# Cross-attention scores of a decoder layer: float32 products on lanes of 32 rows in place of stacked bf16 parts, with the floor as a fourth key chunk

## The chip, the cores and the metric

One Trainium2 chip, the kernel on 8 cores of it. Each core computes 2 of the 16 sequences; no core waits for another. The metric is the device time in microseconds of the slowest core. The median of three runs of the kernel before is 130.19 us.

## What is computed

A decoder layer with post-normalization, 16 sequences of 112 tokens of 256 features, all in float32:

```python
x = layernorm(x + self_attention(x))        # one head, causal; (att @ v + v) normed, then @ Wfc + bfc
x = layernorm(x + cross_attention(x, ctx))  # 16 heads of 16, 375 context rows of 192 features
x = layernorm(x + ffn(x))                   # gate, up and down with blockwise FP4 quantization of x, h and the weights

# cross-attention
q, k, v = (query @ Wq + bq), (ctx @ Wk + bk), (ctx @ Wv + bv)     # each split into 16 heads of 16
attn = clip(einsum('bhqd,bhkd->bhqk', q, k) * 0.25, -1e4, 1e4)
attn = softmax(attn)
attn = where(any(isnan(attn)), 1 / 375, attn)                     # over the whole batch
out = einsum('bhqk,bhkd->bqhd', attn, v) @ Wo + bo
```

## The kernel before, in words

The code is written engine by engine, with semaphores by hand: the order of the work is the order of the calls in each engine's block, and nothing plans it. A core holds both its sequences (b = 0, 1; T = 224 tokens). The stages:

1. *Loads.* SyncE (SP, from L244) issues all loads in one order: xT, Wqk, Wv, the columns of biases, xWkv, the transposed context ctxT, w_gate, then the rest, and last the scan. The scan is the whole input of all cores in 13 pieces of 968 columns, whose upper halves TensorE sums (`scan_values`, 16 products of 64 columns a piece) so that a NaN anywhere is found. Its pieces use rooms that come free late, such as the tiles of the probabilities.
2. *Self-attention and layer norms.* TensorE from L359, ScalarE from L719, VectorE from L944. VectorE has `scales_of(0, 0, 1, 2)` (the block maxima of w_gate, waiting for its DMA) between the row maxima of the self-attention and its output `hs`. The reciprocal square roots are GpSimd's (`root`).
3. *Keys, values, queries.* `keys(b, m)` are two products of 375 columns each for each of 2 blocks m of 128 features; `values(b)` are 6 products of 256 columns; `mean(b)` the mean value row for the NaN case. The features of a head are spread so that block m and partition group give head and feature. Each key and query is split into three bf16 parts whose sum is the float32 value: high on ScalarE (L708, L742), the rest on VectorE (`keys_left` L936, L991), middle on ScalarE or VectorE (L712, L994), low on GpSimd or VectorE (`split_keys` L1233, L996).
4. *Stacking.* SP copies the parts with DMAs into `kst` (6 for each sequence, L269) and `qst` (6 for both, L280): 96 rows hold the six products high*high, high*mid, high*low, mid*high, mid*mid, low*high of a head's 16 features, so that one bf16 product over 96 rows gives a score of nearly float32 precision.
5. *Scores and maxima.* `scores(b, pair)` (L465) are two products of 375 columns into two of the banks 0 to 3; VectorE reads each pair's maxima (`maxima`, L1005). A bank pair is written again when the maxima of two pairs earlier are done. `shifts_high`/`shifts_low` (L1010 to L1026) clamp the maxima and split them into three bf16 parts; `floors` (ScalarE, L765) takes the exponential of the clamped maximum minus 10000, the value that the clip at -10000 gives. `turn_maxima` (L475) transposes both; `maxima_kept` (L767) copies them out; SP copies the shift parts into three more rows of `qst` (L286), and the floor through DRAM into `floor_b` on 125 partitions (L287, L293).
6. *Turned scores.* `scores_turned(b, g)` (L486), g = 3 i + c for 4 heads i and key chunk c of 125: four bf16 products of 112 columns over 99 rows into bank 4 or 5. ScalarE takes the exponential with its sum (`weights`, L782); VectorE clips with the floor (`clip`, L1034).
7. *Products with the values.* `heads_of(b, i)` (L500): 12 products of 112 columns, each onto a lane of 32 output partitions; then transposes, division, NaN replacement, output projection.
8. *FFN.* In between, all three weight matrices are quantized: block scales (VectorE `scales_of`), division (GpSimd `weight_grid`), magnitudes (ScalarE `magnitude`), rounding (VectorE `weight_round(0)` L906, L886 and L887; GpSimd `weight_round(1)`, `(2)`), rescaling (GpSimd `weight_out`), transposes (TensorE `turn_gate_up`, `turn_down`) and copies out (ScalarE `gate_up_kept`, `down_kept`). After the attention the FFN follows, in halves of 352 columns, and the last layer norm.

A semaphore wait stands at the head of an instruction and holds back all that is queued behind it on its engine. TensorE also has `keep_warm(n, bank)`: products without use, of 512 columns in bf16, in places where it would idle: 6 between the end of fc and the queries, 12 before the first scores, 5 between the pairs 1 and 5 of sequence 0, and more behind the cross-attention.

The order on TensorE around the cross-attention is L579 to L693, ScalarE's L817 to L842, VectorE's L1121 to L1159.

Of the kernel before, what the change touches and what calls it, by code (L numbers as in the profile page):

```python
# [6 lines left out]
F32 = mybir.dt.float32  # L7
BF16 = mybir.dt.bfloat16
# [20 lines left out]
TERMS = [(0, 3), (1, 2), (2, 1)]  # L29
ROWS = HD * sum(n for _, n in TERMS)  # L30
SHIFT = 3
# [8 lines left out]
TWO_ONES = 1.0 + 0x3F80 * 2.0 ** -23  # L40
# [23 lines left out]
def decoder_layer(nc, x_own, xT_in, ctxT_in, scan_in, Wqk, Wv, Wfc, columns_in, rows_in, xWq, xWkv, xWo,  # L64
                  w_gate, w_up, w_down, out):
    ctx = ExitStack()
    with ctx:
# [12 lines left out]
        clampc, silu_table = sb("clampc", [N, 1]), sb("silu_table", [N, 1])  # L80
# [6 lines left out]
        xwq, xwo = (sb(n, [128, DK, D]) for n in ("xwq", "xwo"))  # L87
        xwkv = sb("xwkv", [CK, 2, 2, D])
        xwk, xwv = xwkv[:, 0], xwkv[:, 1]
        columns = sb("columns", [128, 5 * DK])  # L90
        bqT, bkT, bvT, gammaT, betaT = (columns[:, i * DK:(i + 1) * DK] for i in range(5))
# [30 lines left out]
        kparts_words = [sb(f"kparts{b}", [128, 3 * DK * NK // 2]) for b in range(NB)]  # L122
        kparts = [w[:].bitcast(BF16).rearrange("p (t m k) -> p t m k", t=3, m=DK) for w in kparts_words]
        krest_words = [sb(f"krest{b}", [128, DK * NK]) for b in range(NB)]
        krest = [w[:].rearrange("p (m k) -> p m k", m=DK) for w in krest_words]
        qparts, qrest = sb("qparts", [128, 3, DK, T], BF16), hT
        kst_words = [sb(f"kst{b}", [ROWS + SHIFT, H * NK // 2]) for b in range(NB)]
        kst = [w[:].bitcast(BF16).rearrange("p (h k) -> p h k", k=NK) for w in kst_words]
        qst_both = sb("qst", [ROWS + SHIFT, H, NB, N], BF16)
        qst = [qst_both[:, :, b, :] for b in range(NB)]  # L130
# [3 lines left out]
        nmx = [sb(f"nmx{b}", [N, 2, 3, HH]) for b in range(NB)]  # L134
        mparts = [sb(f"mparts{b}", [N, 2, 3, HH], BF16) for b in range(NB)]
        floor = [sb(f"floor{b}", [N, 2, HH]) for b in range(NB)]
        mrow = [sb(f"mrow{i}", [3 * HH, N], BF16) for i in range(2 * NB)]
        floorT = [sb(f"floorT{i}", [HH, N]) for i in range(2 * NB)]
# [12 lines left out]
        fx = [w[0:N, 0:2 * D].rearrange("p (i d) -> p i d", i=2) for w in kparts_words]  # L151
# [60 lines left out]
        def turned_weight_bank(done):  # L212
            return bank[4 + done] if done < 3 else bank[7] if done < 6 else bank[2 + done % 2]
# [1170 lines left out]
```

## Time and profile before

| what | us |
|---|---|
| median of 3 runs | 130.19 (128.68 to 131.74) |
| the profiled execution, its own time | 130.69 |
| its span on core 2, the slowest | 128.9 |
| spans of the other cores | 119.7 to 128.1 |
| busy: TensorE / VectorE / GpSimd / ScalarE | 100.4 / 92.7 / 60.2 / 46.1 |

The span runs from the first to the last instruction of a core; the execution's own time is 1.8 us longer. Busy time of TensorE is modelled from the pipeline, and two neighbouring records overlap by the fill of the pipeline. A float32 matrix product has two records and a bf16 product or a transpose one. Names of tiles are as in the code; `warm` in a pair of names stands for the constant of `keep_warm` and of the scan.

### The profile page before, as it was taken

The numbers are of one execution on the slowest core, as the hardware profiler recorded it, in microseconds if no ns is written. First come the engines' busy times: TensorE is split into PE (matmuls) and PEld (weight loads), VectorE is DVE, ScalarE is ACT, GpSimd is POOL, SyncE is SP. The second block draws the span as 40 slices with busy tenths as digits, with TensorE's granted clock in tenths as the row PEclk, the third lists the DMA queues.
The fourth block names the chain that finished last, engine by engine and source line by source line (L and its number), as shares of the span: only waits on it lengthen the run. The fifth ranks groups of instructions, "written<-read, shape, count | busy, mean of one in ns | idle before, by whom it ended". The sixth has DMA issues, their size and how long they took to land.

```text
span 128.9 us, 2202 instructions; the slowest of 8 cores (119.7 to 128.9 us)
## 1 busy us (share of the span) xinstructions
PE 100.4 (78%) x835; PEld 70.7 (55%) x835; DVE 92.7 (72%) x167; ACT 46.1 (36%) x125; POOL 60.2 (47%) x85
## 2 busy tenths in 40 slices
PE   5639989399999502995996289995999899999950
PEld 2139846168696101674895177874867455557430
DVE  5840689997989900889984964949784769999741
ACT  3001061262286000045681243885675223242400
POOL 7200032975259599999999995000002121222031
PEclk9995999958999975569999955999689999999999
DMA  4999999999999999700026159312100000000011
GB/s 125 226 211 247 256 364 377 296 158 161 201 195 247 214 227 342 284 22 0 8 86 213 31 93 297 122 60 94 50 0 5 0 0 0 0 0 3 0 36 36
DMA packets 7342, 17.02 MB, mean 132 GB/s; under 512 B 1072, under 2 KB 3728, under 8 KB 7332
## 3 DMA queue, kind: packets, MB, share of 16 engines
q1 hardware_dynamic: 7332, 16.89, 51.4%
q8 instruction: 6, 0.10, 0.4%
q14 instruction: 4, 0.03, 0.1%
HBM read 13.63 MB, written 0.24 MB: 108 GB/s over the span
## 4 chain that ended last, share of the span: by engine, by line
DMA 33%; DVE 25%; PE 23%; issue 6%; SPq 6%; ACT 3%; POOL 2%; POOLq 0%; DVEq 0%
PE ps L302 19%; DMA floor_b<-floor_rows 10%; DMA raw<-in_w_gate 10%; DMA qst<-qparts 8%; DMA floor_rows<-floorT 5%; PE ps L305 4%; SPq L280 2%; DVE raw L884 2%; DVE fsc L878 2%; DVE raw L886 2%; DVE raw L887 1%; DVE hs L932 1%; DVE prob L1034 1%; DVE wsc L895 1%; DVE fsc L882 1%
## 5 line engine op out<-in xcount | busy, mean ns | idle before, releaser
L1005 DVE TENSOR_REDUCE nmx<-ps 112x2 f32<-112x750 f32 x16 | 14.6, 932 | 8.9 <-PE ps L302 8.7
L782 ACT ACTIVATE prob<-ps 125x448 f32<-125x448 f32 x24 | 12.9, 542 | 10.8 <-PE ps L302 10.7
L1034 DVE SCALAR_TENSOR_TENSOR prob<-prob,floor_b 125x1344 f32<-125x1344 f32 x8 | 12.4, 1555 | 5.6 <-DMA floor_b<-floor_rows 5.1
L302 PE MATMUL ps<-warm 128*128 128x512 bf16 (+1 forms) x47 | 15.0, 437 | 1.8 <-DVE warm L942 1.4
L302 PE MATMUL ps<-kst,qst 96*112 96x375 bf16 x32 | 9.6, 402 | 7.2 <-DMA qst<-qparts 7.2
L302 PE MATMUL ps<-qst,kst 99*125 99x112 bf16 x96 | 10.4, 243 | 2.2 <-DMA qst<-mrow 1.2
L1226 POOL TENSOR_SCALAR rstd<-mv 112x1 f32<-112x1 f32 x4 | 0.9, 222 | 24.0 <-DVE mv L926 24.0
L1254 POOL TENSOR_TENSOR wt<-raw,wsc 128x352 f32<-128x352 f32 x12 | 9.7, 842 | 3.7 <-DVE wsc L903 3.6
L302 PEld LDWEIGHTS ps<-qst,kst 99*125 99x125 bf16 x96 | 8.6, 155 | 3.6 <-ACT prob L782 1.9
L1243 POOL TENSOR_TENSOR raw<-wt,wsc 128x352 f32<-128x352 f32 x12 | 9.6, 832 | 1.7 <-DVE wt L887 1.6
L302 PEld LDWEIGHTS ps<-kst,qst 96*112 96x112 bf16 x32 | 4.2, 159 | 8.8 <-issue 7.7
L302 PEld LDWEIGHTS ps<-warm 128*128 128x128 bf16 x47 | 5.1, 112 | 6.1 <-issue 2.1
L1217 POOL TENSOR_TENSOR x1s<-x_nat,rows 112x512 f32<-112x512 f32 x1 | 1.3, 1267 | 14.1 <-DMA x_nat<-in_x_own 14.1
L302 PE MATMUL ps<-prob,vx 125*32 125x112 f32 x192 | 7.4, 307 | 0.0
L302 PE MATMUL ps<-xT,wqk 128*128 128x224 f32 x16 | 5.0, 491 | 3.1 <-DMA wqk<-in_Wqk 3.1
L698 ACT COPY wgT<-ps 128x512 f32<-128x512 f32 (+1 forms) x3 | 1.7, 550 | 14.6 <-PE ps L305 14.6
L302 PEld LDWEIGHTS ps<-xT,wqk 128*128 128x128 f32 x16 | 4.3, 274 | 4.3 <-DMA wqk<-in_Wqk 4.0
L305 PE MATMUL ps<-ident,raw 128*128 128x128 f32 (+1 forms) x34 | 6.6, 329 | 0.0
L1273 POOL TENSOR_TENSOR wt<-wdT,wt 128x352 f32<-128x352 f32 x4 | 6.3, 1606 | 0.1
L302 PEld LDWEIGHTS ps<-prob,vx 125*32 125x32 f32 x192 | 5.5, 128 | 1.2 <-issue 1.0
L302 PE MATMUL ps<-wdT,krest 128*112 128x256 f32 (+1 forms) x24 | 6.0, 387 | 0.1
L944 DVE MEMSET kst<- 3x3000 f32 x2 | 5.1, 2558 | 1.3 <-issue 1.3
(169 smaller groups left out, 237.7 us busy)
## 6 DMA issues: line engine op xcount, KB each, us to landing
scan<-in_scan SPq DMA_DIRECT2D x6, 484.0 KB, 11.5
kst<-kparts SPq DMA_DIRECT2D x12, 187.5 KB, 8.7
prob<-in_scan SPq DMA_DIRECT2D x4, 484.0 KB, 11.7
floor_b<-floor_rows SPq DMA_DIRECT2D x4, 437.5 KB
kparts<-in_scan SPq DMA_DIRECT2D x2, 484.0 KB, 13.2
raw<-in_w_gate SPq DMA_DIRECT2D x1, 704.0 KB, 13.1
raw<-in_w_up SPq DMA_DIRECT2D x1, 704.0 KB, 13.1
raw<-in_w_down SPq DMA_DIRECT2D x1, 704.0 KB, 14.3
```

What stands on the lines that cost most here:

```text
L280: sp.dma_start(qst_both[row:row + HD], qparts[:, other]).then_inc(queries_stacked, 16)
L302: return nc.tensor.matmul(o, l, r, start=start, stop=stop)
L305: return nc.tensor.transpose(o, i, idt)
L782: nc.scalar.activation(prob[i][:, c, :], bank[4 + g % 2][0:KP, 0:G * N], ACT.Exp, scale=SCALE, accum_out=wsum[b][:, g:g + 1]).then_inc(exp ...
L878: return nc.vector.tensor_reduce(sc_, blocks(src), X, ALU.max, apply_absolute_value=True)
L884: return nc.vector.scalar_tensor_tensor(out=blocks(t0), in0=blocks(src), scalar=UNDER, in1=wide(rs, P), op0=ALU.mult, op1=ALU.mult)
L944: nc.vector.memset(kst_words[b][ROWS:], TWO_ONES).then_inc(ones_ok, 1)
L1005: nc.vector.tensor_reduce(nmx[b][:, half, 1, first:first + 2], ps[0:N, at * 512:(at + 2) * 512].rearrange("p (j k) -> p j k", j=2)[:, :, 0 ...
L1034: nc.vector.scalar_tensor_tensor(out=prob[i][:], in0=prob[i][:], scalar=1.0, in1=fl, op0=ALU.min, op1=ALU.max).then_inc(clip_ok[i], 1)
L1243: return nc.gpsimd.tensor_tensor(blocks(to), blocks(grid), wide(scales, P), ALU.mult)
L1254: last = nc.gpsimd.tensor_tensor(blocks(wt0[w % 2][:, cols]), blocks(raw[w][:, cols]), wide(wsc[w][:, WBLK:][:, blks], 128), ALU.mult)
L1273: last = nc.gpsimd.tensor_tensor(t0[:, cols], t1[:, cols], t0[:, cols], ALU.subtract)
```

## The change

Keys and queries stay in float32 and are not split or stacked. The weights and biases of q and k are padded on the host so that each head's 16 features have a lane of 32 partitions, 4 heads to a block of 128, and 4 blocks (HP) instead of 2. `keysT` holds a key block per 4 heads; the spare rows 16 to 31 of each lane are set to one through the bias (`key_bias`). `queries` is zero except for the block diagonal: head j of a block has its 16 features on lane j and in columns j*112 onward; the shift of all four heads is written into row 16.

- Scores: two float32 products of 375 columns, each over 16 rows of its own lane (lanes 0 and 1, or 2 and 3).
- Turned scores: one float32 product of 448 columns over all 128 rows for each chunk of keys, in place of four bf16 products. There is a fourth chunk (c = -1) ahead of the three: a product of `shift_of` over 32 rows, which gives the shift on 125 partitions; ScalarE's exponential of it writes the floor straight to `floor_b`. 16 groups for each sequence instead of 12 (TURNED = 16).
- The DMAs of the parts, the stacking, the trip of the floor through DRAM, the splitting on all engines, and `keep_warm` up to the first project_att are gone. `mrow` is moved by one DMA for each half, issued by ScalarE.
- The order on every engine is written anew. xWkv grows from 384 to 590 KB, xWq from 256 to 512 KB; w_gate is loaded behind wfc, the rows, x and xwo; all scan pieces follow without the waits for stacking.

```diff
-            for b in range(NB):
-                row = 0
-                for part, times in TERMS:
...
-                        sp.dma_start(kst[b][row:row + HD], kparts[b][:, part]).then_inc(keys_stacked[b], 16)
...
-                    sp.dma_start(qst_both[row:row + HD], qparts[:, other]).then_inc(queries_stacked, 16)
-            load_scan(5, 6, 7, 8, 9)
...
-                    sp.dma_start(floor_b[:, half * HH * N:(half + 1) * HH * N], floor_dram[i].partition_broadcast(KP)).then_inc(floor_in[half], 16)
+            load_scan(*range(PIECES))
...
             def keys(b, *ms):
                 for m in ms:
+                    if b > 0:
+                        pe.wait_ge(keys_ok, HP * (b - 1) + m + 1)
...
             last.then_inc(pv_ps, 1)
-            keys(0, 1)
-            keys(1, 0, 1)
+            keys(0, 1, 2, 3)
+            mean(0)
...
+            keys(1, 0)
             pe.wait_ge(bv_ok, 1)
...
             last.then_inc(fc_ps, 1)
+            keys(1, 1, 2, 3)
             values(0)
-            mean(0)
+            mean(1)
             pe.wait_ge(bo_sum, 1)
-            keep_warm(3, bank[0])
...
-            keep_warm(3, bank[0])
             pe.wait_ge(x1T_ok, 1)
             pe.wait_ge(cross_in, 16)
-            for m in range(DK):
+            pe.wait_ge(keys_ok, HP * NB)
+            pe.wait_ge(values_ok, 2)
+            for m in range(HP):
                 for k in range(DK):
...
             def scores(b, *pairs):
...
+                    if b == 0:
+                        pe.wait_ge(queries_ok, 2 * pair + 2)
...
-                    for j in range(2):
-                        last = mm(bank[at + j][0:N, 0:NK], qst[b][0:ROWS, 2 * pair + j, :], kst[b][0:ROWS, 2 * pair + j, :])
+                    for n in range(2):
+                        j = 2 * (pair % 2) + n
+                        rows_of = slice(j * LANE, j * LANE + HD)
+                        last = mm(bank[at + n][0:N, 0:NK], queries[rows_of, b, m, j * N:(j + 1) * N], keysT[b][rows_of, m, :])
                     last.then_inc(sx_ps[b], 1)
...
+            def scores_turned(b, *ns):
+
+                for n in ns:
+                    i, c = n // (KC + 1), n % (KC + 1) - 1
+                    if n % (TURNED // 2) == 0:
+                        pe.wait_ge(mrow_in[2 * b + n // (TURNED // 2)], 16)
+                    if n > 1:
+                        pe.wait_ge(exp_ok[b], n - 1)
...
+                    if c < 0:
+                        last = mm(at, shift_of[:, :], queries[0:LANE, b, i, :])
+                    else:
+                        last = mm(at, keysT[b][:, i, c * KP:(c + 1) * KP], queries[:, b, i, :])
                     last.then_inc(st_ps[b], 1)
...
+            pe.wait_ge(mean_ok, 1)
+            scores(0, 0, 1, 2, 3)
+            values(1)
+            pe.wait_ge(queries_ok, 3 * G)
+            scan_values(0, 1)
+            scores(0, 4)
+            turn_maxima(0, 0)
+            scan_values(2)
+            scores(0, 5)
+            scan_values(3)
+            scores(0, 6)
             pe.wait_ge(values_ok, 2 * NB)
...
+            scores_turned(0, 0, 1)
+            scores(0, 7)
+            scores_turned(0, 2, 3)
+            scores(1, 0)
...
+            def queries_out(*ms):
+                for m in ms:
+                    act.wait_ge(q_ps, m + 1)
+                    for j in range(G):
+                        rows_of = slice(j * LANE, j * LANE + HD)
+                        nc.scalar.activation(queries[rows_of, :, m, j * N:(j + 1) * N], bank[4 + m][rows_of, 0:T].rearrange("p (b n) -> p b n", b=NB),
+                                             ACT.Identity, bias=bqT[rows_of, m:m + 1]).then_inc(queries_ok, 1)
...
             act.wait_ge(x1T_ps, 1)
             copy(x1T[:], bank[3][:, 0:DK * T].rearrange("p (k n) -> p k n", n=T)).then_inc(x1T_ok, 1)
+            act.wait_ge(qzero_ok, 1)
+            queries_out(0, 1, 2, 3)
+            values_out(1)
             magnitude(0)
...
+            maxima_kept(1, 1)
+            magnitude(2)
+            weights(1, 2, 3, 4, 5)
...
             maxima(0, 0, 1, 2, 3)
-            shifts_high(0, 0)
-            maxima(0, 4)
-            shifts_low(0, 0)
...
+            shifts(0, 0)
+            weight_round(0)
+            maxima(0, 4, 5, 6, 7)
+            shifts(0, 1)
+            scales_of(2, 0, 1, 2, 3)
+            weight_limit(1)
+            maxima(1, 0, 1, 2)
             clip(0, 0)
```

On VectorE `scales_of(0, ...)` moves behind the first layer norm, `scales_of(2, ...)` from there to behind the maxima of sequence 0, and `weight_round(0)` from ahead of the first maxima to behind the fourth. On TensorE, scan pieces, weight transposes, `heads_of` and turned scores follow interleaved in a new order up to `project_att(0)`; `turn_down(0)` and `(1)` stand between `heads_of(1, 1)` and `heads_of(1, 2)` as before. The tail behind that is unchanged.

## Rows read from the trace of the kernel before

**Rows 1.** The cores of the profiled execution: span and mean granted TensorE clock

```profile
core 2: 128.9 us, clock 0.893
...
core 4: 128.1 us, clock 0.785
...
core 6: 119.7 us, clock 0.922
```

**Rows 2.** The chain that ended last on core 2: start us, us, what

```profile
3.52 13.11 DMA raw<-in_w_gate
...
40.82 9.85 DMA qst<-qparts
...
62.64 7.05 DMA floor_b<-floor_rows
```

**Rows 3.** Stages of core 2: stretch, us, busy (instructions) of each engine, PEclk, DMA share, GB/s

```profile
50.81:97.93 47.12, 39.94 (x584) 32.03 (x585) 35.92 (x60) 23.98 (x75) 28.75 (x31) 0.83 0.31 100
97.93:128.90 30.97, 24.11 (x103) 13.93 (x103) 22.34 (x60) 8.51 (x24) 5.95 (x11) 1.00 0.03 8
```

**Rows 4.** Stages of core 4, same columns

```profile
74.00:97.90 23.90, 23.41 (x348) 19.12 (x341) 16.98 (x37) 15.27 (x47) 3.69 (x6) 0.74 0.26 87
98.00:128.00 30.00, 24.78 (x89) 14.74 (x87) 20.71 (x52) 7.38 (x21) 5.95 (x11) 0.81 0.03 8
```

**Rows 5.** Timeline of TensorE before the scores, core 2: start us, us, instructions

```profile
19.33 3.96 PE L302 MATMUL ps<-cT,xwkv 96*128 96x375 f32 x12
25.27 0.60 PE L305 MATMUL ps<-ident,hs 112*128 112x112 f32 x4 [1.99 <-DVE hs L932]
...
27.02 3.27 PE L302 MATMUL ps<-wfc,hT 128*112 128x256 f32 x8
30.13 2.75 PE L302 MATMUL ps<-xwkv,cT 96*125 96x256 f32 x12
32.73 0.95 PE L302 MATMUL ps<-csum,xwkv 96*128 96x1 f32 x8
...
35.35 1.78 PE L302 MATMUL ps<-xT,xwq 128*128 128x224 f32 x8
```

**Rows 6.** Timeline of TensorE in the middle, core 2

```profile
59.79 0.49 PE L302 MATMUL ps<-kst,qst 96*112 96x375 bf16 x2
...
60.94 0.62 PE L302 MATMUL ps<-scan,warm 128*128 128x64 bf16 x16
...
62.71 0.65 PE L302 MATMUL ps<-qst,kst 99*125 99x112 bf16 x8
...
81.50 0.61 PE L305 MATMUL ps<-ident,raw 128*128 128x128 f32 x4
...
85.58 1.36 PE L302 MATMUL ps<-prob,vx 125*32 125x112 f32 x48
```

**Rows 7.** TensorE by microsecond, core 2: stretch, us, busy, PEclk, DMA share, GB/s

```profile
28.00:29.00 1.00, 1.00 (x4) 0.50 1.08 166
```

**Rows 8.** Groups by line, core 2: line engine op names shapes xcount | busy, mean ns | idle

```profile
L1005 DVE TENSOR_REDUCE nmx<-ps 112x2 f32<-112x750 f32 x16 | 14.6, 932 | 8.9 <-PE ps L302 8.7
L782 ACT ACTIVATE prob<-ps 125x448 f32<-125x448 f32 x24 | 12.9, 542 | 10.8 <-PE ps L302 10.7
L1034 DVE SCALAR_TENSOR_TENSOR prob<-prob,floor_b 125x1344 f32<-125x1344 f32 x8 | 12.4, 1555 | 5.6 <-DMA floor_b<-floor_rows 5.1 <-ACT prob L782 0.5
...
L887 DVE SCALAR_TENSOR_TENSOR wt<-wt 128x1408 f32<-128x1408 f32 x1 | 2.6, 2581 | 0.0
...
L886 DVE SCALAR_TENSOR_TENSOR wt<-wt 128x1408 f32<-128x1408 f32 x1 | 2.2, 2202 | 0.0
...
L698 ACT COPY vx<-ps 125x512 f32<-125x512 f32 (+1 forms) x4 | 1.7, 481 | 1.4 <-PE ps L302 1.4
...
L703 ACT ACTIVATE wt<-wt 128x1408 f32<-128x1408 f32 x1 | 1.4, 1379 | 0.0
...
L742 ACT ACTIVATE qparts<-ps,columns 128x224 bf16<-128x224 f32 x2 | 0.9, 443 | 0.3 <-PE ps L302 0.3
```

More of the change, by code:

```diff
@@ L28 @@
 HT = len(FT) // 2
-TERMS = [(0, 3), (1, 2), (2, 1)]
-ROWS = HD * sum(n for _, n in TERMS)
-SHIFT = 3
+LANE = 32
+HP = H // G
+TURNED = HP * (KC + 1)
 SCALE = HD ** -0.5
@@ L86, in decoder_layer @@
         wv, wfc = (sb(n, [128, DK, D]) for n in ("wv", "wfc"))
[L87 to L91, printed above, removed]
+        xwq, xwo = sb("xwq", [128, DK, HP * 128]), sb("xwo", [128, DK, D])
+        xwkv = sb("xwkv", [CK, 2, HP * 128 + D])
+        xwk, xwv = xwkv[:, :, 0:HP * 128], xwkv[:, :, HP * 128:]
+        columns = sb("columns", [128, 2 * HP + 3 * DK])
+        bqT, bkT = (columns[:, i * HP:(i + 1) * HP] for i in range(2))
+        bvT, gammaT, betaT = (columns[:, 2 * HP + i * DK:2 * HP + (i + 1) * DK] for i in range(3))
+        upper, key_bias = sb("upper", [128, 1]), sb("key_bias", [128, HP])
+        shift_of = sb("shift_of", [LANE, KP])
         rows = sb("rows", [N, 2, D])
@@ L119, in decoder_layer @@
         rstd_h, rstd_x = sb("rstd_h", [N, NB]), sb("rstd_x", [N, NB])
[L122 to L130, printed above, removed]
+        late_words = [sb(f"late{b}", [128, 4 * D]) for b in range(NB)]
+        keysT = [sb(f"keysT{b}", [128, HP, NK]) for b in range(NB)]
+        queries = sb("queries", [128, NB, HP, G * N])
         vx = [sb(f"vx{b}", [KP, KC, H, 32]) for b in range(NB)]
         vmeanT = sb("vmeanT", [128, NB, DK])
[L134 to L138, printed above, removed]
+        nmx = [sb(f"nmx{b}", [N, H]) for b in range(NB)]
+        neg = [sb(f"neg{b}", [N, H]) for b in range(NB)]
+        mrow = [sb(f"mrow{i}", [HH, N]) for i in range(2 * NB)]
         floor_b = sb("floor_b", [KP, H * N])
@@ L770, in maxima_kept, with weights @@
                 act.wait_ge(mT_ps, i + 1)
-                copy(mrow[i][:], bank[7][0:3 * HH, 0:N // 2].bitcast(BF16))
-                copy(floorT[i][:], bank[7][0:HH, 256:256 + N]).then_inc(mT_ok, 1)
-            def weights(b, *gs):
-                for g in gs:
-                    i, c = g // KC, g % KC
+                copy(mrow[i][:], bank[7][0:HH, 0:N]).then_inc(mT_ok, 1)
+                act.wait_ge(mT_ok, i + 1)
+                nc.scalar.dma_start(queries[HD:HD + 1, b, half * HP // 2:(half + 1) * HP // 2, :], mrow[i][:]).then_inc(mrow_in[i], 16)
+            def weights(b, *ns):
+                for n in ns:
+                    i, c = n // (KC + 1), n % (KC + 1) - 1
                     if c == 0 and b == 0:
@@ L993, in _ @@
[L993 to L998 removed]
             def maxima(b, *pairs):
                 for pair in pairs:
[L1002 to L1003 removed]
+                    at = pair % 2 * 2
@@ L1204, in _ @@
             nc.gpsimd.memset(mhalf[:], -0.5).then_inc(pool_step, 1)
-            for _ in range(3):
+            nc.gpsimd.memset(shift_of[:], 1.0).then_inc(pool_step, 1)
+            for _ in range(4):
                 steps.next()
+            pool.wait_ge(pool_step, steps.n)
+            nc.gpsimd.affine_select(out=shift_of[:], in_=shift_of[:], compare_op=ALU.is_ge, fill=0.0, base=-HD, pattern=[[0, KP]], channel_multiplier=1).then_inc(pool_step, 1)
+            steps.next()
             for b in range(NB):
```

375 lines of the change are left out of this document (127 added, 248 removed).

## The prediction

> **What bounds the kernel now.** Start with the spans of all cores: 119.7 to 128.9 us, and not in the order of their clocks: core 2, the slowest, has 0.893, core 4 has 0.785 and is 0.8 us shorter [rows 1]. So TensorE alone does not set the end. The chain that ended last on core 2 says what does: three DMA steps of 13.1, 9.9 and 7.1 us [rows 2]. The first is w_gate, for whose maxima VectorE waits in front of the self-attention; the second is the restacking of the query parts, behind which the first cross-attention scores start (TensorE at 50.81); the third is the floor going through DRAM. Then the stages of core 2: from the first scores (50.81) to the last product of probabilities and values (97.93) TensorE is busy 39.9 of 47.1 us, and what follows takes another 31.0 us [rows 3]. I call these the middle and the tail. TensorE has 7 us of slack in the middle, and it runs there at a mean clock of 0.83. On core 4 it has none: 23.4 of 23.9 us busy at 0.74 [rows 4]. So the middle is a stage where TensorE is nearly full and waits for DMAs; a change that removes the waits and adds work to TensorE has to be summed on TensorE.
>
> **How long a float32 product takes.** A float32 product shows as two records: keys(0, 1) and keys(1, 0, 1) are 6 products of 375 columns, 12 records in 3.96 us, 0.66 each; less the last one's fill, 0.63, or 1.69 ns a column [rows 5]. values(0), 6 products of 256 columns, took 2.75 us: the same rate. In bf16 the same 375 columns are a quarter: two of them took 0.49 us with their fill [rows 6].
>
> **Front, to the first scores.** TensorE's program there, in order, at full clock: the end of pv at 19.4 is kept. keys(0, 1..3) 3.8 -> 23.2; mean(0) 0.95 -> 24.2 [rows 5]. The normalized h is ready by then: its transposes began at 25.3 [rows 5], and VectorE no longer waits for w_gate in front of it nor has w_gate's maxima and scales to do, which I put at 1.8 us; h then comes at about 23.5. If it were 1 us later, 0.3 would show. hT 0.5, keys(1, 0) 1.3, bv*Wo 0.9 -> 26.9. fc took 3.27 us for 4 products [rows 5] because TensorE had idled for 1.99 us before hT [rows 5] and the granted clock was 0.50 [rows 7]; now there is no gap, so 4 x 0.43 = 1.7 -> 28.6. keys(1, 1..3) 3.8, values(0) 2.6, mean(1) 0.95 -> 36.0; the second layer norm (3.9 us from fc to the turned x1 now) is hidden behind them. x1T and its copy 1.1 -> 37.3. Queries: 8 products of 224 columns instead of 4, twice the 1.78 us [rows 5], less fill: 3.1 -> 40.5. The first scores can start at **40.7 instead of 50.8**. Removed on the way: all splitting into parts, 18 stacking DMAs and the 9.9 us of rows 2. ScalarE's 16 query copies at 0.44 us (the price of L742, same columns on fewer partitions) [rows 8] run from 38.6 to 45.8, pair p of scores needs 2p+2 of them, so they keep pace with VectorE's maxima at 0.93 and bind little.
>
> **Loads and fills.** xwkv and xwq grow by 460 KB together, wfc and xwo go ahead of w_gate, and all 13 pieces of the scan follow the weights without a wait for keys or queries. What can be late is keys_in: with 0.2 MB more ahead of cT, and 2.7 MB landed with w_gate at 16.6 us, 0.16 MB/us, that is 1.3 us at most. On core 2 no wait for it stands on the chain, so I take nothing and keep 1 us for the range. The zeroing of `queries` on VectorE (in place of two memsets) and the new constants on GpSimd lie beside the wait for wqk. The scan's pieces 10 to 12 load beside the first mrow transfer, hidden in the gap below.
>
> **Middle, TensorE's sum at full clock.** (1) Turned scores: 32 groups (24, and 8 for the floor) of 448 columns, 32 x 0.75 = 24.0; before 24 groups at 0.30 (8 records of two groups in 0.65 us) [rows 6] = 7.2. (2) Scores: 16 pairs. Before 0.35 a pair. After, two products of 375 columns on different lanes. If they run side by side 0.63, if one behind the other 1.26; between neighbours that use the whole array the fill shows too. The nearest row is the product with the values, on lanes of 32 output rows: 24 products of 112 columns took 1.36 us [rows 6], where one behind the other they would need 24 x 0.19 = 4.5. So nearly four ran at once. I take side by side plus fill: 0.8 x 16 = 12.8. (3) values(1), moved here: 2.6. (4) Input scan 13 x 0.5, transposes of weights 34/4 x 0.45, values products 8 x 0.66, each a row of [rows 6] less its overlap: 6.5 + 3.8 + 5.3. (5) Small turns and the projection: 2.9. Sum 57.9 us, 26.6 more than the same list before. Started at 40.7 it ends at **98.6 at the earliest**, against 97.9 now. The 10 us won in front are spent, without a single wait. The 23 keep_warm products that go (up to the fifth pair) filled idle time, and cost nothing where TensorE is full; only in the gap below is their cover gone.
>
> The Trainium skill ("TensorE: Matmul & The Clock Gate", Part 3: Packing small matmuls) gives 3.07 times for four row lanes of 32. By that a pair would be 0.82 us, an estimate from that page; no run here shows row lanes yet.
>
> **Waits that the new order adds.** VectorE now has weight_round(0) between maxima(0, 3) and maxima(0, 4). It waits for magnitude(0), which ScalarE reaches only after all query copies (45.8) and values_out(1), that is after values(1) on TensorE. That one starts behind scores(0, 3) at about 44.1 and ends at 46.9; two copies of 0.43 and magnitude 1.37 [rows 8] give 49.2. Then VectorE rounds for 2.2 + 2.6 us -> 54.0 and takes the maximum of pair 4 -> 54.9. TensorE meanwhile does scan, scores(0, 4), the first turned maxima, scores(0, 5), and is out of work at 50.7, since scores(0, 6) needs the bank of pair 4: a gap of **4.2 us**. Behind a gap of 2 us the trace shows clock 0.50 for 3 us [rows 7], behind 7 us longer; I count 2.2 us of work lost. Behind scores(0, 6) wait turned scores and thus every exponential. Later ScalarE (0.54 a group and a short read of the sum, together under TensorE's 0.75) and VectorE (8 clips of 1.56, 8 maxima) [rows 8] are no longer last. A last 0.9 us for the end: the final clip (1.56) stands between the last exponential and the last values product, part of it beside turn_down. 98.6 + 4.2 + 2.2 + 0.9 = 105.9. The move of mrow to ScalarE's queue costs its sequencer four issues, and ScalarE has that slack. w_down is rounded on GpSimd some 25 us later than now, since magnitude(2) is queued behind maxima_kept(1, 1); it may come just late for turn_down(0), up to 2 us, which stays in the range. Removed from VectorE: krest, the query parts and most of the chains of shifts; it isn't the bound afterwards, so I price that at nothing beyond the waits above.
>
> **Tail.** Unchanged code, 31.0 us. 105.9 + 31.0 = 136.9 span; the profiled execution took 130.69 for a span of 128.9, so 138.7; it stands 0.5 above the median of the runs, so **138.2 us**.
>
> **Rivals.**
> A, *floor reached, no change*: the weight_round wait is covered (the load of queries on ScalarE is shorter on 16 partitions, so all comes earlier). Then only the sum of TensorE counts: 98.6 + 31.0 + 1.8 - 0.5 = 131. For it: everything but TensorE has slack. Against it: the order of the queues is fixed, and values(1) stands behind scores(0, 3).
> B, *faster*: TensorE does not bind, because a lane product is hidden beside others (rows of the array are independent) and costs only its start, say 0.25 a pair: 16 x 0.55 = 8.8 less, and with that the gap too is partly filled: 98.6 - 8.8 + 31.0 + 1.3 = 122. It decides faster from 0.6 us a pair less than I take and no stall. Against it: each pair waits for a bank of VectorE, so its neighbours are full-array products.
> C, *lanes one behind the other*: 16 x 0.63 = 10 us more, less 2 hidden in the gap: 146.
> D, *clock*: on core 4 the granted clock is 0.81 in the tail and wherever it works [rows 4], although its neighbour core 6 has 0.922 on average [rows 1]. There all is TensorE's: front 27 us of dense work / 0.81 = +6.3, middle 57.9 / 0.81 = 71.5, gap 3.3, cold start 1.5, then 30: 40.7 + 6.3 + 76.3 + 30 + 1.8 = 155. Now such a core is not the slowest, since others wait for DMAs; after the change it is. The denser float32 work on all cores speaks for it; that few cores show it now, against. The Trainium skill (same page, Part 1: The HAM clock gate) says a die goes to 13/16 of the clock when three of its cores run dense matmuls, which is this case and this level; the trace agrees in the level, on core 4, and not in that all cores of the die show it.
>
> **How the numbers follow.** Forecast 138.2: 0.52. D 0.19. A 0.13. C 0.09. B 0.05. Something slower still, 0.02. The forecast's own range is 134 to 144. The range 131 to 155 leaves out B, half of A and the upper part of D: 2 in 10. A measurement here tells about 2% from no change (127.6 to 132.8): faster 0.05, same 0.13, slower 0.82.
>
> **What would show it.** Right: first scores near 41; keys and queries on TensorE without a gap from 12 to 40; pairs of scores of 0.6 to 0.8 us; turned scores at 0.75 a group; TensorE idle 3 to 5 us in front of scores(0, 6), released by VectorE after L886/L887 work, then clock 0.50; the last values product at 104 to 108; no DMA of more than 3 us on the chain behind the first 20 us. Wrong: TensorE idle more than a sixth of the middle (then ScalarE or VectorE binds), a pair at 1.3 (C), 0.81 on the slowest core throughout (D), or a tail that is not 31.

## The result, and the profile after

The changed kernel takes 158.18 us, median of 4 executions (154.8 to 175.04); the kernel before took 130.27 in the same job. By the executions that can be compared, 154.8 and 156.39 us for the new kernel, it is 1.201 times as long, with a 95% interval of 1.159 to 1.244: slower. In some executions of most kernels here one to three neighbouring pairs of cores (0 and 1, 2 and 3, ...) ran at a lower clock nearly throughout (0.81, where a trace shows it); medians hold such executions, and where I compare spans I take cores outside such pairs. The profiled execution took 156.39 us for a span of 154.7, 17.8 more than the 136.9 that I had summed.

The cores of the changed kernel (answers to [rows 1]):

```profile
core 1: 147.8 us, clock 0.901
core 2: 154.7 us, clock 0.872
core 3: 147.3 us, clock 0.927
...
core 6: 152.1 us, clock 0.905
```

Now the spans mostly follow the clocks, which they did not before; core 1 is an exception. From the page of core 2: TensorE by slices of the span with the granted clock, and the chain that ended last, by engine and by line:

```profile
PE   6595899999879967999999999986899989999970
PEclk9999555999995598579999999995556999999997
...
PE 61%; DVE 16%; DMA 8%; ACT 7%; issue 3%; SPq 1%; POOL 1%; ACTq 0%; POOLq 0%; DVEq 0%
PE ps L256 57%; DMA cT<-in_ctxT 8%; PE ps L259 4%; ACT prob L742 2%; DVE raw L843 2%; DVE fsc L837 1%; DVE raw L845 1%; DVE raw L846 1%; DVE nmx L940 1%; DVE fsc L841 1%; DVE wt L845 1%; DVE wt L846 1%; ACT wt L769 1%; ACT wt L661 1%; ACT wdT L661 1%
```

The three DMA steps of [rows 2] are gone; one is left, the load of the context at the very start. TensorE is most of the chain, from the keys to the last product of probabilities and values. There are four stretches in which the second line shows a 5, and over most of them the first line shows an 8 or a 9: TensorE nearly full, at half its clock. The stages of core 2 in the manner of [rows 3], front, middle and tail, and then four stretches at the lower level with one at the higher between them:

```profile
core 2: us, PE busy (x) PEld busy (x) DVE busy (x) ACT busy (x) POOL busy (x), PEclk, DMA share, GB/s
7.00:43.29 36.29, 33.30 (x134) 24.29 (x135) 13.97 (x31) 11.15 (x26) 10.75 (x15) 0.86 0.86 270
43.29:123.65 80.36, 73.72 (x588) 37.82 (x588) 39.58 (x50) 37.18 (x91) 37.91 (x38) 0.83 0.06 20
123.65:154.70 31.05, 24.18 (x103) 13.97 (x103) 22.71 (x60) 8.51 (x24) 6.32 (x12) 0.97 0.03 7
...
16.20:26.70 10.50, 10.06 (x21) 5.77 (x20) 6.04 (x13) 1.97 (x4) 3.08 (x5) 0.51 0.99 343
46.90:53.60 6.70, 6.70 (x40) 5.29 (x39) 1.29 (x3) 2.70 (x7) 0.00 (x0) 0.50 0.00 1
60.70:67.80 7.10, 7.10 (x13) 2.30 (x14) 3.36 (x6) 2.00 (x6) 0.46 (x1) 0.53 0.00 1
69.00:87.00 18.00, 18.00 (x144) 8.30 (x143) 9.58 (x10) 8.10 (x22) 16.78 (x16) 1.00 0.01 2
104.90:118.70 13.80, 12.30 (x43) 5.77 (x44) 4.77 (x9) 4.04 (x12) 8.26 (x10) 0.51 0.00 1
```

The middle took 80.4 us where I had 65.2. Its 73.7 busy us at a mean clock of 0.83 are 61.2 us of work at full clock (57.9 in my sum), 12.5 us given away to the clock (2.2), and 6.6 us without work (5.1). The tail is 31.05 (31.0). The four stretches begin at a gap or just behind one; TensorE's timeline shows the gaps (start, length, idle time in brackets):

```profile
14.91 1.63 PE L256 MATMUL ps<-cT,xwkv 96*128 96x375 f32 x4 [1.69 <-DMA cT<-in_ctxT]
...
19.19 7.55 PE L256 MATMUL ps<-cT,xwkv 96*128 96x375 f32 x12
...
40.07 3.29 PE L256 MATMUL ps<-xT,xwq 128*128 128x224 f32 x16 [0.62 <-ACT xT L656]
43.29 0.90 PE L256 MATMUL ps<-keysT,queries 16*112 16x375 f32 x8
45.31 1.73 PE L256 MATMUL ps<-keysT,queries 16*112 16x375 f32 x8 [1.12 <-DVE nmx L940]
...
46.97 5.48 PE L256 MATMUL ps<-xwkv,cT 96*125 96x256 f32 x12
...
59.06 0.89 PE L256 MATMUL ps<-keysT,queries 16*112 16x375 f32 x4 [2.23 <-DVE nmx L940]
...
75.02 1.01 PE L256 MATMUL ps<-queries,shift_of 32*125 32x448 f32 x2
75.96 1.02 PE L256 MATMUL ps<-queries,keysT 128*125 128x448 f32 x2
76.90 0.89 PE L256 MATMUL ps<-keysT,queries 16*112 16x375 f32 x4
77.72 0.66 PE L259 MATMUL ps<-ident,raw 128*128 128x128 f32 x4
...
85.98 0.92 PE L256 MATMUL ps<-queries,keysT 128*125 128x448 f32 x2
86.73 0.62 PE L256 MATMUL ps<-late,warm 128*128 128x64 bf16 x16
...
105.74 0.61 PE L256 MATMUL ps<-flag,ones 128*128 128x14 f32 x2 [1.53 <-DVE flag L972]
```

The same 12 records of keys that took 3.96 us in [rows 5] take 7.55, and values(1) takes 5.48 where values(0) took 2.75. The gaps alone do not say when the clock falls: the one of 1.12 us stands on all eight cores, and seven of them fell behind it, but core 7 did not; at the one of 1.5 us six fell, but cores 0 and 3 did not; behind the one in front of scores(0, 6), 2.2 to 2.9 us, all eight fell. The stretch in the front is on core 2 alone.

At full clock two more things can be read from the starts. A pair of scores keeps TensorE for 0.82 us (76.90 to 77.72), with two products of 0.63 in it. A turned group keeps it for 0.94 (75.02 to 75.96) in some places and for the 0.75 of my sum in others (85.98 to 86.73); the mean over the groups of all cores that ran at full clock without a wait is 0.89. The predicted gap stands at 59.06. VectorE shows what it waits for there:

```profile
54.78 1.62 DVE L845 SCALAR_TENSOR_TENSOR wt<-wt 128x1408 f32<-128x1408 f32 x1 [6.56 <-ACT wt L661]
56.44 1.62 DVE L846 SCALAR_TENSOR_TENSOR wt<-wt 128x1408 f32<-128x1408 f32 x1
57.99 1.78 DVE L940 TENSOR_REDUCE nmx<-ps 112x2 f32<-112x750 f32 x2
```

It stands idle for 6.56 us, since weight_round(0) waits for the magnitudes, rounds in 3.2 us (I had 4.8), and then takes the maximum that scores(0, 6) needs.

### The profile page after: what moved, and what is told of

It reads as the page before. It is cut to its first block, busy times and chain, and to the rows that moved or that the text cites. A ratio compares the mean times of both kernels' runs of the same rounds, so it can differ in the third digit from the quotient of the medians.

```text
span 154.7 us, 2166 instructions; the slowest of 8 cores (147.3 to 154.7 us)
## 1 busy us (share of the span) xinstructions
PE 135.2 (87%) x832; PEld 77.3 (50%) x832; DVE 79.9 (52%) x144; ACT 58.1 (38%) x141; POOL 58.7 (38%) x83
## 4 chain that ended last, share of the span: by engine, by line
PE 61%; DVE 16%; DMA 8%; ACT 7%; issue 3%; SPq 1%; POOL 1%; ACTq 0%; POOLq 0%; DVEq 0%
PE ps L256 57%; DMA cT<-in_ctxT 8%; PE ps L259 4%; ACT prob L742 2%; DVE raw L843 2%; DVE fsc L837 1%; DVE raw L845 1%; DVE raw L846 1%; DVE nmx L940 1%; DVE fsc L841 1%; DVE wt L845 1%; DVE wt L846 1%; ACT wt L769 1%; ACT wt L661 1%; ACT wdT L661 1%
## 5 line engine op out<-in xcount | busy, mean ns | idle before, releaser
L256 PE MATMUL ps<-queries,keysT 128*125 128x448 f32 x48 | 28.6, 707 | 0.0
L953 DVE SCALAR_TENSOR_TENSOR prob<-prob,floor_b 125x1344 f32<-125x1344 f32 x8 | 12.5, 1568 | 10.9 <-ACT prob L742 10.9
L256 PE MATMUL ps<-keysT,queries 16*112 16x375 f32 x64 | 14.0, 541 | 3.3 <-DVE nmx L940 3.3
L256 PE MATMUL ps<-cT,xwkv 96*128 96x375 f32 x32 | 14.6, 612 | 1.7 <-DMA cT<-in_ctxT 1.7
L256 PEld LDWEIGHTS ps<-queries,keysT 128*125 128x125 f32 x48 | 9.3, 232 | 9.7 <-issue 6.0
L256 PEld LDWEIGHTS ps<-cT,xwkv 96*128 96x128 f32 x32 | 7.7, 244 | 7.0 <-issue 2.9
L256 PE MATMUL ps<-queries,shift_of 32*125 32x448 f32 x16 | 9.2, 654 | 0.3 <-ACT prob L742 0.3
L256 PE MATMUL ps<-warm 128*128 128x512 bf16 (+1 forms) x24 | 8.1, 460 | 1.5 <-DVE warm L895 1.5
L256 PE MATMUL ps<-xwkv,cT 96*125 96x256 f32 x24 | 8.2, 511 | 0.0
L673 ACT ACTIVATE queries<-ps,columns 16x224 f32<-16x224 f32 x16 | 7.0, 439 | 1.6 <-PE ps L256 1.2
L256 PEld LDWEIGHTS ps<-xwkv,cT 96*125 96x125 f32 x24 | 6.0, 257 | 2.0 <-ACT queries L673 0.5
```

Of the source, the lines that this page charges most:

```text
L256: return nc.tensor.matmul(o, l, r, start=start, stop=stop)
L673: nc.scalar.activation(queries[rows_of, :, m, j * N:(j + 1) * N], bank[4 + m][rows_of, 0:T].rearrange("p (b n) -> p b n", b=NB), ACT.Ident ...
L953: nc.vector.scalar_tensor_tensor(out=prob[i][:], in0=prob[i][:], scalar=1.0, in1=fl, op0=ALU.min, op1=ALU.max).then_inc(clip_ok[i], 1)
```

## Experiments

My theory after this reading: the work is what I summed, plus up to 0.19 us a turned group, and the rest is the clock, which falls behind short gaps that I had not priced. The rival: float32 work as dense as this cannot keep the clock, gaps or not.

**e1_warm**: the changed kernel with its gaps filled.

```
+ keep_warm(5, bank[7])    # ahead of keys(0, 0)
+ keep_warm(3, bank[0])    # ahead of the copy of the turned x1
+ keep_warm(5, bank[4])    # behind scores(0, 1)
+ keep_warm(12, bank[4])   # ahead of scores(0, 6)
+ keep_warm(6, bank[2])    # ahead of count_nan(0)
+ keep_warm(3, bank[3])    # ahead of turn_att(0)
```

The wait for the values, which stood behind scores(0, 6), stands ahead of the twelve, here and in every kernel below that has them.

> The changed kernel with 34 keep_warm products (512 columns, bf16) put where its TensorE idles: 5 in front of the wait for keys_in, 3 in front of x1T_ok, 5 behind scores(0, 1), 12 in front of scores(0, 6), 6 in front of count_nan(0), 3 in front of turn_att(0). Theory 1 (the clock): on core 2 some 27 us of the middle and 10 us of the front ran at a granted clock of 0.50 behind idle gaps of 1.1 to 2.2 us; with the gaps filled the clock stays near 1.00, mean granted clock above 0.95, and the spans fall from 147 to 155 us to 137 to 142 us. Rival (float32 products do not hold the clock, or another engine sets the pace): clock or time stay, spans 147 us or more.

Median of 6: 165.34 (144.64 to 168.7), lowest 144.64. Five of the six had a pair of cores at 0.76 to 0.80 or cores with long stretches at 0.50. The profiled one (153.93 us) has both outcomes side by side, and that told most. Two of its cores, then their stages:

```profile
core 2: 136.9 us, clock 1.000
core 3: 152.2 us, clock 0.896
```

```profile
core 3: us, PE busy (x) PEld busy (x) DVE busy (x) ACT busy (x) POOL busy (x), PEclk, DMA share, GB/s
...
55.80:83.00 27.20, 27.20 (x81) 10.56 (x77) 11.40 (x14) 7.37 (x21) 15.49 (x16) 0.50 0.01 1
83.00:107.00 24.00, 22.91 (x270) 12.35 (x269) 9.80 (x11) 11.56 (x30) 8.21 (x7) 1.00 0.01 2
```

Core 2, at its full clock, takes 136.9 us, the span of my sum. That the two agree to the tenth is luck: its first scores start at 36.87 us, 3.8 before my 40.7, and its middle, to 105.85, takes 69.0 where I had 65.2. What it does show is that the same float32 work, as dense as here, can hold the full clock. Core 3 lost its clock at 55.8 and worked on without any pause for 27 us at 0.50. So a full TensorE does not win the clock back soon, and I could not yet say that the loss came from a gap: the timeline of core 3 showed only 0.24 and 0.31 us of idle time there. The rival, in the form that dense float32 work loses the clock on some cores, was still alive.

**e2_round_later**: weight_round(0) behind shifts(0, 1) on VectorE, to take the predicted gap away.

```
  shifts(0, 0)
- weight_round(0)
  maxima(0, 4, 5, 6, 7)
  shifts(0, 1)
+ weight_round(0)
```

> The changed kernel with VectorE's weight_round(0) moved from behind maxima(0, 3) to behind shifts(0, 1). Theory of the wait: the gap in front of scores(0, 6) (2.2 us on core 2, 2.9 on core 3) goes, and with it the slow clock behind it (7 us at 0.50, 3.5 us lost): 4 to 6 us less, if VectorE's 8.4 us of weight work does not open a gap of its own in front of scores(1, 1) or (1, 2). Rival: the gap only moves there, time within 2 us.

Median of 5: 174.87, lowest 160.86, that is 4.5 us and more above the two comparable executions of the changed kernel; neither the theory (4 to 6 us less) nor its rival (within 2 us) had that. The gap changed its owner: TensorE runs through scores(0, 6), and then waits for the row of shifts.

```profile
54.85 1.65 PE L256 MATMUL ps<-queries,shift_of 32*125 32x448 f32 x2 [2.15 <-DMA queries<-mrow]
```

Behind it this core, the slowest, stood at 0.50 from 55.0 to 85.8 us, where the changed kernel's cores had at most 20.5 us in one stretch.

**e3_warm_round**: e1 and e2 together.

> Both edits of the two runs before. If TensorE's own work binds once the clock holds, this is 1 to 3 us under the first (the 2.2 us gap becomes work), spans 135 to 140 us; it stays clearly over the kernel before, 127 us, since the sum of TensorE's work alone ends the middle some 6 us later than there. If it comes under 130 us, my sum of the work is wrong.

Median of 5: 157.65; lowest 148.46, its cores at clocks of 0.951 to 0.974 and spans of 142.8 to 146.7. The 135 to 140 us that I expected for the spans were missed. Filling wins back most; the later rounding adds nothing to it.

**e4_bf16**: the type of the four tiles alone changed; the scores are then less exact.

```
- keysT, queries, mrow, shift_of in float32
+ keysT, queries, mrow, shift_of in bf16
```

> The changed kernel with keysT, queries, mrow and shift_of in bf16 (one rounded part only, so the scores lose their low parts; work and order otherwise the same). Theory (the float32 passes are what TensorE pays): a turned group falls from 0.94 us to about 0.38 (one pass of 448 columns, 0.19, and the same 0.19 around it), a pair of scores from 0.82 to 0.35: 32 x 0.56 + 16 x 0.47 = 25 us less TensorE work. Then ScalarE (0.73 a group) and VectorE take over and the time falls by 15 to 22 us, to 133 to 140 us. Rival (the order and the idle gaps cost most): less than 8 us.

Median of 4: 145.56, lowest 138.46, 16 us under the best of the changed kernel, as expected of less float32 work. Here TensorE waits (for maxima 4.9 us, for exponentials 2.5, for the row of shifts 2.4 in the middle) and the clock of the cores is 0.82 to 0.86, lower than with float32. Less dense work has the worse clock: that spoke for the gaps.

**e5_bf16_warm**: e4 with the fillers of e1.

> e1 with keys, queries, shifts and their selector kept as bf16: a group streams its columns once at a quarter of the price, and the gap fillers of e1 stand. TensorE then has about 24 us less work in the middle (32 groups at 0.2 to 0.25 in place of 0.94, 16 pairs at 0.25 in place of 0.82 make 31 us less, of which 7 turn into waits for the exponentials). Theory (float32 work dense on every core is what cannot hold the clock, gaps or not): with the float32 part of the middle gone, the clock stays at 0.95 and more on most cores, spans 122 to 128, 126 to 132 us, about the kernel before. Rival (the clock falls whatever the type of the work, by a limit of the chip on the day): clocks of 0.85 to 0.93 with stretches at 0.50 as in e1, 136 to 142 us. The scores are less exact in this kernel.

Median of 4: 140.74, lowest 137.88; all cores between 131.1 and 136.2 at clocks of 0.90 to 0.92, with a stretch at 0.50 of 17 to 20 us on each. The theory under test was here the float32 one; its number, 126 to 132, missed, and so did its reason: with the float32 part of the scores gone the clock was worse than in e1. What stood ahead of the fall on core 6 were two gaps that the float32 products had filled until then:

```profile
51.75 0.37 PE L256 MATMUL ps<-keysT,queries 16*112 16x375 bf16 x2 [1.29 <-DVE nmx L947]
53.93 0.63 PE L256 MATMUL ps<-queries,shift_of 32*125 32x448 bf16 x1 [1.81 <-DMA queries<-mrow]
```

Behind them the clock is 0.50 from 54 to 74 us, with TensorE busy 19.5 of these 20 us.

**e6_full_rows**: e1 with each score product over all 128 rows, in place of a lane of 16.

```
- queries[rows_of, b, m, j * N:(j + 1) * N], keysT[b][rows_of, m, :]
+ queries[:, b, m, j * N:(j + 1) * N], keysT[b][:, m, :]
```

Each pair of sequence 0 now waits for all four copies of its block of queries.

> e1 with each score product over all 128 rows in place of a lane of 16: queries are zero outside their lane, so the result is the same and only the rows change. If lanes run side by side because their rows of the array differ (my step of the sum), a pair now takes 2 x 0.63 plus 0.2 = 1.4 to 1.5 us in place of 0.82, the middle is 9 to 11 us longer on a core at full clock: 146 to 148 on such a core against 136.9. Rival C (lanes one behind the other anyway, other things made the pair short): pair and span unchanged, 137 at full clock.

Median of 5: 166.48 (166.26 to 166.6): in each execution at least one pair of cores was at 0.82 and took 164 us. The others took 143.8 to 148.4 at 0.98 and more. Core 4 of the profiled one, a pair and what follows it:

```profile
76.58 1.42 PE L256 MATMUL ps<-keysT,queries 128*112 128x375 f32 x4
77.84 0.61 PE L256 MATMUL ps<-late,warm 128*128 128x64 bf16 x16
```

A pair keeps TensorE for 1.26 us, twice 0.63, where it kept it for 0.82 in lanes. Core 2, at a clock of 1.000 in both, goes from 136.9 to 144.2: 7.3 us, and 16 x (1.26 - 0.82) = 7.0. The lanes do run side by side; rival C is out. And in the profiled execution no core outside the pair lost its clock in the middle, with more float32 work than any other kernel here. On these six cores TensorE has no gap of 0.2 us or more from 20 to 80 us: the longer pairs closed also the short ones that e1 had left. That was against the second theory as well.

**e7_before_cold**: the kernel before without its keep-warm products up to the fifth pair of scores, which the change drops too.

> The kernel before without its keep-warm products up to the fifth pair of scores (23 products, the same that the change dropped). Theory (dropping them costs the new kernel its clock, while the kernel before has waits to hide a slow TensorE): clock 0.50 appears behind the wait for the restacked queries and in the first scores, 3 to 5 us longer, 133 to 136 us. Rival (they cost and win nothing, the fall of the clock comes from the float32 work): within 1.5% of before.

Median of 6: 132.31 against 130.3; the ratio is 1.0176, interval 1.005 to 1.030. That has the sign of the theory but is below its 133 to 136, and the interval reaches into the rival's 1.5%, so this run does not settle it. The clocks of the profiled execution fell to 0.84 to 0.91, from 0.89 to 0.94 outside the lower pair of the kernel before: a slower TensorE costs this kernel little. That this is because it waits for DMAs anyway is my reading.

**e8_gate_late**: the kernel before, with the loads and the scales of w_gate placed as in the change.

```
- sp.dma_start(raw[0][:], w_gate)      # ahead of rows, x_nat, wfc, xwo
+ sp.dma_start(raw[0][:], w_gate)      # behind them
- scales_of(0, 0, 1, 2)                # ahead of the normalisation of h
+ scales_of(0, 0, 1, 2, 3)             # behind it
```

> The kernel before with one part of the change alone: w_gate is loaded behind wfc and xwo, and its maxima and scales stand behind the first layer norm. If the 13.1 us step of the chain behind w_gate is real and the rest follows, the first scores come 2 us earlier, where the restacking of the queries and then the floor through DRAM follow at once: 1 to 2.5 us less, 127.5 to 129.5. Rival (the input of scan and weights is bound by the queue, and magnitude(0) and with it weight_round come later in front of the maxima): no gain or 1 us more.

Median of 8: 132.62 against 130.3, lowest 129.31 against 128.13; no gain, as the rival says. On its slowest core the transposes of h start at 21.76 with a gap of 0.21 in place of 25.27 and 1.99, and the scores at 50.57 in place of 50.81:

```profile
21.76 0.60 PE L305 MATMUL ps<-ident,hs 112*128 112x112 f32 x4 [0.21 <-DVE hs L932]
...
32.65 0.60 PE L305 MATMUL ps<-ident,x1s 112*128 112x112 f32 x4 [3.14 <-DVE x1s L932]
...
50.57 1.47 PE L302 MATMUL ps<-kst,qst 96*112 96x375 bf16 x4 [6.81 <-DMA qst<-qparts]
```

The 13.1 us step for w_gate was real, and its removal is worth nothing while the restacking sets the start of the scores. Part of the 3.5 us is gone already in the wait for x1s.

**e9_split**: e1 with each turned group as two products of 224 columns, with the same weights.

```
- last = mm(at, keysT[b][:, i, c * KP:(c + 1) * KP], queries[:, b, i, :])
+ for u in range(2):
+     half_of = slice(u * G * N // 2, (u + 1) * G * N // 2)
+     last = mm(at[:, half_of], keysT[b][:, i, c * KP:(c + 1) * KP], queries[:, b, i, half_of])
```

> e1 with each turned group as two products of 224 columns with the same weights, same work. A group takes 0.94 us at full clock in e1, of which 0.75 is its columns. Theory (the weight load of a product that stands behind a semaphore wait isn't pulled ahead of the wait, 0.19 once a group): the second half follows its first without a wait, so the group grows by 0.03 to 0.05 only, 0.97 to 1.0, and a core at full clock takes 137.5 to 139. Rival (0.19 is the price of every product of this shape, or of a change of form to another bank): the group becomes 1.13, 32 x 0.19 = 6 us more, 143 on a core at full clock.

Three executions, each with a slow pair (median 161.65). In the profiled one cores 3 and 6, at 0.998 and 0.990, took 137.6 and 137.1 us; e1 had 136.9 and 136.5 at 1.000 and 0.998. From the timeline of core 6:

```profile
75.99 1.02 PE L256 MATMUL ps<-queries,keysT 128*125 128x224 f32 x4
76.94 0.89 PE L256 MATMUL ps<-keysT,queries 16*112 16x375 f32 x4
```

The group still keeps TensorE for 0.95 us, split or not, so what stands on top of its columns is paid once a group and not once a product. That part of the theory holds. Its reason does not: the second turned group of all has no semaphore wait in the code and costs the same. In e11 on core 4 it is the second row:

```profile
51.78 1.01 PE L256 MATMUL ps<-queries,shift_of 32*125 32x448 f32 x2
52.73 1.02 PE L256 MATMUL ps<-queries,keysT 128*125 128x448 f32 x2
53.67 0.89 PE L256 MATMUL ps<-keysT,queries 16*112 16x375 f32 x4
```

What it is stays open, but it goes with the neighbours: in front of a pair in lanes a group keeps TensorE for 0.95 us (51.62 to 52.57 on core 2 of e1), in front of a pair in full rows for 0.85 (54.86 to 55.71 on core 2 of e6), and between weight transposes and a piece of the scan for 0.75.

**e10_one_fill**: the changed kernel with 12 keep-warm products in the predicted gap alone.

```
+ keep_warm(12, bank[4])   # ahead of scores(0, 6)
```

> The changed kernel with 12 keep-warm products in the one gap that I had predicted, in front of scores(0, 6), and in no other. Theory (each gap of a microsecond costs its own stretch at 0.50, about 3.5 us of work): the stretch behind that gap goes on all undisturbed cores, those behind keys_in, behind scores(0, 1) and at count_nan stay; spans 3 to 4 us shorter than 147 to 155, so 144 to 151; 151 to 153 us. Rival (one gap is enough, or the float32 work itself loses the clock): less than 1.5 us won.

Median of 4: 164.73, the lowest 152.93, with spans of 138.0 to 150.7 and 144.6 in the mean, where the changed kernel had 147.3 to 154.7 and 150.1. The slowest core won the 4 us of the theory. The stretch behind the filled gap is gone on four cores; on the other four at most 6.8 us of it are left, behind 0.24 us in front of scores(0, 6) that the twelve products did not cover. The other gaps keep their price: around turn_att(0) there are 10 to 14 us at 0.50 on five of the eight cores, on core 2 in the last of these stages:

```profile
core 2: us, PE busy (x) PEld busy (x) DVE busy (x) ACT busy (x) POOL busy (x), PEclk, DMA share, GB/s
...
80.00:104.00 24.00, 21.40 (x234) 11.52 (x233) 11.19 (x16) 11.32 (x29) 11.87 (x11) 0.98 0.01 2
104.00:122.00 18.00, 16.69 (x141) 9.24 (x139) 8.44 (x21) 9.23 (x24) 7.50 (x9) 0.74 0.00 1
```

**e11_more_fill**: e1 with cover for the two short waits that core 3 had shown.

```
- keep_warm(12, bank[4])
+ keep_warm(14, bank[4])
  scores(0, 6)
+ keep_warm(3, bank[4])
  scores_turned(0, 0, 1)
```

> e1 with 5 more keep-warm products: 14 in place of 12 before scores(0, 6), and 3 between it and the first turned scores, where cores 3 and 7 of e1 had waits of 0.24 and 0.31 us for VectorE's maxima and for the row of shifts, and then ran 27 us at 0.50 with TensorE full. Theory (those two short waits made the clock fall there): no core of an undisturbed pair has a stretch at 0.50 behind 50 us, clocks of 0.98 and more, 137 to 142 us on every such core. Rival (the float32 work of the narrow lanes loses the clock by itself): stretches at 0.50 in the middle on some cores as before.

Median of 4: 143.7, lowest 142.35; by the executions that can be compared 1.094 times the kernel before, interval 1.082 to 1.107. The shortest span of the profiled one, the lowest clock and the longest span:

```profile
core 3: 137.4 us, clock 0.994
...
core 5: 140.3 us, clock 0.977
core 6: 140.6 us, clock 0.997
```

From 15 to 135 us every core has a mean clock of 1.00: the float32 stretch that had run at 0.50 for 27 us on core 3 of e1 runs at full clock on all eight. In one of the four executions (150.77 us), though, core 2 took 149.0 at 0.930.

This decides between the two theories. The changed kernel, e1, e11 and e6 have the same float32 work or more; with the gaps filled it ran at full clock, and on the six cores of e6 and the eight of e11 there was no stretch at 0.50 in the middle. It was the gaps, not the float32 work.

What the five last products are worth is less sure. e11 ran on another chip than e1. On that chip e9 has the fillers of e1, and there too cores 3, 4, 6 and 7 kept 1.00 throughout. And the size of a short gap does not tell what follows. In e9 core 2 fell for 17 us behind a single gap of 0.24 us, and core 3 with the same gap did not fall; in e11 core 6 had one of 0.63 us at 54.41, and kept its clock.

**e12_before_fill**: the same cover given to the kernel before.

```
+ keep_warm(6, bank[1])    # ahead of the transposes of h
- keep_warm(12, bank[4])
+ keep_warm(30, bank[4])   # ahead of the first scores
```

> The kernel before with its cover for the clock made longer: 6 keep-warm products in the 1.2 to 2.0 us in front of the transposes of h, and 30 in place of 12 in the 3.6 to 9 us in front of the first scores. Theory (the same law: a gap of a microsecond costs a stretch at 0.50): fc takes 1.7 in place of 3.3 us, first scores 1 to 1.5 us earlier, 1 to 2 us less in all, 128 to 129.3. Rival (the chain there is of DMAs and VectorE, which the clock doesn't touch): within 0.7% of before.

Median of 8: 131.29 against 132.27 (11 executions), lowest 128.5 against 130.23. The sign is the theory's, the size is within what can be told from no change. Its slowest core still has 1.59 us idle and a slow fc, so the six products were too few there:

```profile
23.39 0.60 PE L305 MATMUL ps<-ident,hs 112*128 112x112 f32 x4 [1.59 <-DVE hs L932]
25.14 3.59 PE L302 MATMUL ps<-wfc,hT 128*112 128x256 f32 x8 [0.28 <-ACT hT L734]
```

## Why the prediction was wrong

The direction was right, and so was the reason for it: the front's gain is spent on TensorE, which becomes the bound. The number was 20.0 us low by the median, 16.6 and 18.2 by the two executions that can be compared.

- *Chain without DMAs*: right. Only the load of the context is left, 11.73 us at the start. I had named a late keys_in and kept 1 us for it; the wait (1.7 us on core 2) cost more than itself, since the keys behind it ran at 0.50, on core 2 alone.
- *First scores at 40.7*: 43.29 on core 2, 36.87 on core 2 of e1, where the clock held. From the end of pv it is 20.5 us there, and I had 21.3; on the changed kernel 24.1, the difference being the keys at 0.50. In e1 pv had ended 2.8 us sooner, which is the rest. My list for the front adds up to 40.2 and not to 40.7.
- *Turned groups at 0.75*: mis-sized, 0.75 to 0.95 and 0.89 in the mean, 32 x 0.14 = 4.5 us. I took the price of columns from keys and values products, and most turned groups pay something on top once, which no row of before showed.
- *Pairs of scores at 0.8, side by side*: right, 0.82 alone and 1.26 in full rows (e6). The Trainium skill ("TensorE: Matmul & The Clock Gate", Part 3: Packing small matmuls) gives 3.07 times for four lanes, and 4 x 0.63 / 3.07 = 0.82 us, an estimate from that page, is for four lanes; I had put it down for a pair. Four lanes took 0.83 (36.87 to 37.70 on core 2 of e1), so the trace agrees; that a pair takes as long as four is what the traces add, and that the estimate fits the pair is luck.
- *Sum of TensorE 57.9*: 61.2 by the profile. The groups account for 4.5, and other terms were some 1 too high.
- *Gap of 4.2 in front of scores(0, 6)*: right in place and owner, 2.23 in size: the two passes of VectorE took 3.2 us, not 4.8. I had also left out gaps of 1.12 (behind scores(0, 1), for a maximum) and of 1.53 (count_nan(0), for the flags).
- *Cold work 2.2 us*: **this is the step that failed.** It is 12.5 us in the middle, and 4.7 in the front, where 33.30 us busy at 0.86 are 28.6 of work and I had counted nothing. I took from [rows 7] that a gap costs a short slow stretch, and only looked at the largest gap. The rows of after show the slow stretches going on under full work for 7 to 14 us, 27 in e1, and most of them starting at gaps that I had not counted. The trace of before had such a stretch too: core 2 at 0.50 from 74.10 to 80.90 with TensorE busy for 6.47 us of it, behind waits of 1.18, 1.89 and 0.78 us. That the keep-warm products "cost nothing where TensorE is full; only in the gap below is their cover gone" was the sentence that misled me: they stood in front of the queries and among the first pairs of scores, where the new order has gaps of 0.62 and 1.12 us. e11 fills these and the others with 39 products and gets 11 to 14 us back (154.8 and 156.39 to 142.35 to 143.82, the execution of 150.77 left out) with not one product of the change taken out.
- *Tail 31.0*: right, 31.05.
- *Rival A*: out, since the gap is there. *Rival B*: out, a pair costs 0.82 also between neighbours. *Rival C*: out by e6. *Rival D*, a core at 0.81 throughout and 155 us: it happens, on pairs of cores, and gives not 155 but 164 to 169 us in e1 and e6 (in e7 only 131 to 136). It is not what made the two comparable executions slow, whose cores show 0.872 to 0.928 from stretches at 0.50.

So of the 17.8 us between sum and span, about 10 are the clock in the middle, 3 more work on TensorE, 1.5 more idle time, and 2.6 the front, which is the clock again.

What stays open: what a turned group pays on top of its columns, why the clock falls behind a short gap on one core and not on another with the same gap, and what makes a pair of cores take the lower level in one execution and not in the next.

## What to carry to other kernels

When a change makes TensorE the bound, the clock becomes part of its price: list every gap of the new order and cover them before judging the change. Those of 1.1 to 2.9 us were followed by slow stretches on most cores here, those of a few tenths on some. A keep-warm product that looks idle in the old profile has to be judged by the new order of waits. A product's price read from another kind of product can be too low: here it was by 0.14 us in the mean, 32 times.

## What the runs showed of the hardware

- The clock, once down to 1.2 GHz, stayed there with TensorE busy 27.20 of 27.20 us (e1, core 3), while core 2, with the same program, kept 2.4 GHz. Ahead of the fall core 3 had idled for 0.24 and 0.31 us, one soon after the other; core 2 only for 0.23. That is no rule: core 2 of e9 fell behind 0.24 us alone, and core 6 of e11 kept 2.4 GHz behind 0.63.
- The level of 0.81 came on neighbouring pairs of cores and held from near the start to the end: in e6 on cores 0 and 1 (0.825 and 0.822 in the mean of the span) while the six others, with the same full TensorE, had 0.98 to 1.00. The Trainium skill ("TensorE: Matmul & The Clock Gate", Part 1: The HAM clock gate) speaks of a whole die when three of its cores run dense matmuls. Here all four did, and two of them went down; the measurement decides.
- Two float32 products of 375 columns on lanes of 16 rows take 0.89 us with their fill, and four took 0.90 (43.29 of the changed kernel, 8 records). Over all rows two took 1.26 from start to start (e6), and 0.82 in lanes.
